# Turning the score maxima of an attention step with one 128x16 transpose, one place later in TensorE's order

## The edit

The maxima of a step lie in `neg_max` as 4 heads by 4 tiles of queries, so that all 16 columns are contiguous in the order in which the rows are wanted. One transpose turns them into 16 rows of 128, where four transposes made 4 rows of 512. The copy to `max_rows` is of 16x128, where it was 4x512, and each of the two DMAs reads 8 rows of 128 elements, where it read 2 rows of 512. In the first turn (k = 0) of a step the transpose stands behind the second maximum product, where it stood ahead of it.

```diff
-        neg_max = sb("neg_max", [P, G, C, HG])
-        max_rows = sb("max_rows", [HG, 2, S], F32R)
+        neg_max = sb("neg_max", [P, G, HG, C])
+        max_rows = sb("max_rows", [HG * C, 2, P], F32R)
...
                 for jj in range(2):
-                    sp.dma_start(q_stack[TILE * jj + MAX_ROW:TILE * jj + TILE, g].bitcast(F32),
-                                 max_rows[2 * jj:2 * jj + 2, g % 2, :].bitcast(F32)).then_inc(max_rows_loaded[g], 16)
+                    row = q_stack[TILE * jj + MAX_ROW:TILE * jj + TILE, g]
+                    sp.dma_start(row.bitcast(F32).rearrange("r pp (c t) -> r (pp c) t", c=C),
+                                 max_rows[2 * C * jj:2 * C * (jj + 1), g % 2, :].bitcast(F32)).then_inc(max_rows_loaded[g], 16)
...
-                nc.scalar.copy(max_rows[:, slot, :], ps[0:HG, 7, :]).then_inc(max_rows_ready, 1)
+                nc.scalar.copy(max_rows[:, slot, :], ps[0:HG * C, 7, 0:P]).then_inc(max_rows_ready, 1)
...
-                nc.vector.tensor_reduce(neg_max[:, g, qt, col:col + 1], ps[:, ring_bank(step, u), :], AX.X, ALU.max, negate=True).then_inc(max_taken, 1)
+                nc.vector.tensor_reduce(neg_max[:, g, col, qt:qt + 1], ps[:, ring_bank(step, u), :], AX.X, ALU.max, negate=True).then_inc(max_taken, 1)
...
-                for qt in range(C):
-                    last = nc.tensor.transpose(ps[0:HG, 7, chunk(qt)], neg_max[:, g, qt, :], ident[:])
-                last.then_inc(max_turned, 1)
+                of_heads = neg_max[:, g].rearrange("p h c -> p (h c)")
+                nc.tensor.transpose(ps[0:HG * C, 7, 0:P], of_heads, ident[:]).then_inc(max_turned, 1)
...
                     scores(n, step, 2 * k + 1)
+                    if has_max:
+                        max_scores(n + 2, step + 2, 2 * k + 1)
                     if k == 0 and has_next:
                         turn_max(n + 1, (g + 1) % G, None if first else n)
...
-                    if has_max:
-                        max_scores(n + 2, step + 2, 2 * k + 1)
                     if k == 1 and not first:
                         products(n - 1, (g - 1) % G, C - 1)
```

## What the kernel has to compute

```python
aperture, expression = sigmoid(x @ Wa + ba), sigmoid(x @ We + be)
inner, outer, v = heads(x @ Wi), heads(x @ Wo), heads(x @ Wv)      # 16 heads of width 8
attn = softmax(einsum('bhqd,bhkd->bhqk', inner, outer) / sqrt(8))
attn = attn * aperture_q * expression_k
attn = attn / (attn.sum(-1) + 1e-8)
converged = einsum('bhqk,bhkd->bhqd', attn, v)
# converged is rotated and scaled by head, and multiplied by Wout
```

## The kernel as it stood

| | |
|---|---|
| time, median of 3 runs | 489.17 us (488.62 to 490.08) |
| profiled execution, its time | 489.82 us |
| its span | 488.1 us |
| TensorE matmul, busy | 405.4 us (83%) |
| VectorE, busy | 386.9 us (79%) |
| ScalarE, busy | 236.1 us (48%) |
| chain that ended last, by engine | PE 60%, DVE 16%, issue 14%, ACT 7% |

### One profiled run, no edit

How to read it: one execution, slowest core, us unless ns; L and a number is a source line. 1 busy time by engine, 2 the same in 40 slices (tenths; PEclk the granted TensorE clock), 3 DMA queues, 4 the chain that set the end, 5 groups by cost and what they waited for, 6 DMA issues and landing times.

```text
span 488.1 us, 7791 instructions
## 1 busy us (share of the span) xinstructions
PE 405.4 (83%) x2252; PEld 217.5 (45%) x2252; DVE 386.9 (79%) x841; ACT 236.1 (48%) x439; POOL 54.5 (11%) x103
## 2 busy tenths in 40 slices
PE   2703999999778989999999999999987109999995
PEld 2600456776453543333333333334437003567764
DVE  6698948789789888888888888888536789578883
ACT  2400453332431267777777777777883103533322
POOL 5520002112000010000000000000005400012210
PEclk9999999999896579999999999999997558999998
DMA  6100002223077801111111111100200000021113
GB/s 175 45 0 0 1 1 66 64 64 86 10 283 226 310 36 45 46 44 48 42 49 49 48 40 51 50 16 2 66 1 0 0 0 2 1 64 61 38 31 86
DMA packets 25384, 27.48 MB, mean 56 GB/s; under 512 B 3729, under 2 KB 17041, under 8 KB 25297
## 3 DMA queue, kind: packets, MB, share of 16 engines
q1 hardware_dynamic: 25360, 27.20, 18.2%
HBM read 17.08 MB, written 9.98 MB: 55 GB/s over the span
## 4 chain that ended last, share of the span: by engine, by line
PE 60%; DVE 16%; issue 14%; ACT 7%; POOL 1%; DMA 1%; ACTq 0%; DVEq 0%; POOLq 0%
PE ps L1151 11%; PE ps L1161 10%; PE ps L1135 6%; PE ps L1037 5%; DVE probs L747 4%; ACT probs L598 3%; DVE neg_max L809 3%; PE ps L1052 3%; PE ps L1020 3%; PE ps L1022 3%; PE ps L1021 3%; PE ps L1053 3%; PE ps L962 2%; PE ps L1170 2%; PE ps L1143 2%
## 5 line engine op out<-in xcount | busy, mean ns | idle before, releaser
L809 DVE TENSOR_REDUCE neg_max<-ps 128x1 f32<-128x512 f32 x256 | 162.1, 680 | 19.9 <-PE ps L1135 19.4
L598 ACT ACTIVATE probs<-ps 128x512 f32<-128x512 f32 x256 | 136.9, 592 | 48.6 <-PE ps L1151 47.6
L1135 PE MATMUL ps<-stacks 63*128 63x512 f32 x256 | 103.5, 503 | 2.3 <-DVE neg_max L809 2.0
L1151 PE MATMUL ps<-stacks 64*128 64x512 f32 x256 | 88.5, 452 | 5.4 <-ACT probs L598 5.4
L1151 PEld LDWEIGHTS ps<-stacks 64*128 64x128 f32 x256 | 39.0, 189 | 73.4 <-ACT probs L598 65.1
L1161 PE MATMUL ps<-probs,v_ext 128*32 128x512 f32 x512 | 69.0, 611 | 0.0
L1135 PEld LDWEIGHTS ps<-stacks 63*128 63x128 f32 x256 | 42.3, 196 | 22.1 <-DVE neg_max L809 14.0
L524 ACT CAST stacks<-ps 128x512 fp32r<-128x512 f32 x32 | 17.2, 589 | 67.8 <-PE ps L1001 67.8
L770 DVE TENSOR_TENSOR vae_and_gates<-heads_out,ps 128x512 f32<-128x512 f32 x32 | 21.9, 686 | 21.2 <-ACT heads_out L532 18.8
L452 POOL TENSOR_TENSOR w_lo<-w_gu,w_hi 128x512 fp32r<-128x512 f32 x16 | 20.7, 1300 | 149.5 <-ACT w_hi L511 149.5
L747 DVE TENSOR_TENSOR probs<-slot_row,slot 128x1024 f16<-128x1024 f16 x32 | 36.5, 1216 | 0.1
(11 more groups left out here) (150 smaller groups left out, 554.5 us busy)
## 6 DMA issues: line engine op xcount, KB each, us to landing
stacks<-parts_dram SPq DMA_DIRECT2D x64, 128.0 KB, 2.4
parts_dram<-part_hi SPq DMA_DIRECT2D x8, 512.0 KB, 3.7
parts_dram<-part_lo SPq DMA_DIRECT2D x8, 512.0 KB, 5.1
w_gu<-in_L_ffn_Wg_dram SPq DMA_DIRECT2D x16, 128.0 KB, 2.1
w_gu<-in_L_ffn_Wu_dram SPq DMA_DIRECT2D x16, 128.0 KB, 2.2
wd_sb<-in_L_ffn_Wd_dram SPq DMA_DIRECT2D x16, 128.0 KB, 2.2
x<-in_L_attn_x_dram SPq DMA_DIRECT2D x4, 256.0 KB, 3.8
stacks<-k_rows_dram SPq DMA_DIRECT2D x2, 512.0 KB, 6.6
```

Of the source, the lines that this page charges most:

```text
L598: nc.scalar.activation(probs[:, u // HG, u % HG, :], ps[:, RING + ring_bank(step, u), :], ACT.Exp, scale=SCORE_SCALE).then_inc(probs_ready, 1)
L809: nc.vector.tensor_reduce(neg_max[:, g, qt, col:col + 1], ps[:, ring_bank(step, u), :], AX.X, ALU.max, negate=True).then_inc(max_taken, 1)
L1135: nc.tensor.matmul(ps[:, ring_bank(step, u), :], q_stack[rows, g, pp, chunk(qt)], k_stack[rows, g, pp, :], start=True, stop=True).then_inc ...
L1151: nc.tensor.matmul(ps[:, RING + ring_bank(step, u), :], k_stack[rows, g, pp, chunk(c)], q_stack[rows, g, pp, :], start=True, stop=True).th ...
```

## On the chip

The kernel now needs 1.5% less time.

The changed kernel takes 482.30 us (median of 4 runs, 482.08 to 483.71), the kernel before 489.31 us in the same comparison (488.62 to 490.08). The ratio is 0.9848, with a 95% interval from 0.9826 to 0.9870: 7.0 us less, faster by 1.5%. The profiled execution has a span of 480.8 us, where that of before had 488.1 us.

What follows compares the result with a forecast made beforehand. TensorE was taken to set the pace, with ScalarE on the chain near a step's start. Overlapping gains of 0.5 us in 15 steps, 7.5 us, were cut to 7.0 us: 482.2 us, between 479.0 and 485.8 us.

Steps and rivals of the forecast that it cites:

- Three transposes fewer free TensorE by 0.33 us a step: Attention, the turn of maxima on TensorE: three of four transposes go, each further one adding 0.11 us, TensorE free 0.33 us sooner.
- The copy is 0.27 us shorter for ScalarE: ScalarE's copy of the maxima, 128 elements a row for 512: 0.47 us to the next exponential becomes an estimated 0.2 us.
- On ScalarE 0.25 us of wait and 0.27 us of copy go: Start of a step: earlier score product and shorter copy save ScalarE 0.52 us, value products following; 0.5 us a step expected.
- The second maximum product ahead of the turn removes VectorE's idle time of 0.46 us: Start of a step: VectorE's 0.46 us idle behind the turn goes, and the turn's wait for the last maximum is filled.
- 15 steps of 0.5 us, and a little off for the last ones: Attention steps holding a turn: 7.5 us, less a little for VectorE's delays and last steps without maximum products; 7.0 us taken.
- A denser stream might cost TensorE its clock: TensorE in attention: denser products lower its granted clock of 1.00 for some steps, about 493 us; chance of slower 0.02.

## Review

### Why the prediction came out, and which of its steps did not

The kernel went from 489.31 to 482.30 us (ratio 0.9848, 0.9826 to 0.9870), and 482.2 us was forecast. The main cause is that TensorE makes one transpose a step for four: with that alone, the copy kept at 512 columns and the turn (the transpose of the maxima) kept in its old place, the kernel took 485.31 us beside 489.49 us, 4.2 of the 7.0 us. With four transposes put back into the changed kernel and nothing else, it took 484.81 us, 2.5 us more; that is less than 4.2 us because the new place then does a part of the same work. ScalarE's shorter copy gives most of the rest: alone it gave 487.87 us, 1.6 us. Both together, in the old place, took 482.31 us, as much as the whole change. The two alone add up to 5.8 us, and the two together gave 7.5 us beside their own 489.79 us, a difference that lies within the intervals of these times; from the first to the last transpose of the heads' outputs, where the attention steps lie, they gave 4.1 us, 1.7 us and, together, 5.9 us.

A step of the attention is seen here in two pieces: from its first score product to its first value products, and from there to the next value products. That the forecast came so close is in part luck, as the steps below show: sizes that were off made up for each other.

- **Three transposes fewer free TensorE by 0.33 us a step.** Right. With one transpose alone, the first piece fell from 2.08 to 1.77 us, by 0.31 us. All four kernels with one transpose stand at 1.77 or 1.78 us, whatever their copy and place: the fourth score product needs the bank that the first exponential reads, and in the changed kernel its weight load waits 0.21 us for that exponential.
- **The copy is 0.27 us shorter for ScalarE, from 0.47 us to an estimated 0.2 us.** The size was off, and not all of it counts. From the copy's start to the next exponential's it is 0.14 us now (254.19 to 254.33), so ScalarE is free 0.33 us sooner. But the kernel gains only 0.15 us by it, in the second piece: the copy of the heads' outputs, next but one on ScalarE, waits for value products on TensorE. With the copy of the maxima alone shortened, the heads' copy starts 1.14 us after the start of those products, where before it was 1.33 us; the products themselves last 1.06 us.
- **On ScalarE 0.25 us of wait and 0.27 us of copy go, 0.52 us, and the value products come forward by about as much; taken as 0.5 us a step.** Measured 0.46 us a step (11.93 to 11.47 us), and 0.31 and 0.15 us from the two parts alone. The sum was nearly right by luck, by way of two errors against each other: the first counted was 0.25 us of wait where 0.31 us are gained, and the second 0.27 us where 0.15 us are. What failed is that the value products would come forward by as much as ScalarE: they come 0.31 us sooner and no more, and with the short copy the heads' copy waits for them. In the kernel before, ScalarE did hold the chain from the copy of the maxima to the heads' copy; shortening the copy moves the chain to the value products.
- **The second maximum product ahead of the turn removes VectorE's idle time of 0.46 us and fills the turn's wait.** VectorE waits no more behind the first reduction of a step. The turn had no such wait on the chain: it stood behind TensorE's second score product, and it starts 0.66 us after the step's first score product in the kernel before and 0.67 us after it in the changed one. As a gain this step failed. With the turn back in its old place and the rest kept, VectorE waits 0.15 us there again and the kernel took 482.31 us, the same. By itself the new place does give 0.22 us a step (486.45 us beside 489.79 us), which the prediction did not count: it lets the second maximum product run beside the second score product, on different rows of TensorE's array. But that shortens the same first piece, which one transpose already brings down to 1.77 us.
- **15 steps of 0.5 us, and a little off for the last ones.** The total came out, its make-up less so. Of the 7.3 us between the spans of the two traces, 6.0 us lie between the first and the last turn of the heads' outputs, 1.5 us ahead of them and -0.2 us behind. Twelve of the 15 steps there gave 5.7 us (144.3 to 138.6 us between copies of the heads' outputs) and the last three only 0.3 us (32.7 to 32.4 us), far less than three times 0.5 us. Of the 1.5 us ahead, 0.4 us are older than the first reduction and not the change's, and 0.64 us come from a turn that the 15 steps leave out, the very first: its four transposes took 1.01 us, its one takes 0.37 us, at a granted clock of 0.50.
- **A denser stream might cost TensorE its clock.** It did not: the granted clock is 1.00 from 180 to 340 us in both traces.

The Trainium skill, ScalarE: Activation LUTs, section "What ACT_TABLE_LOAD costs", has an instruction of ScalarE grow by 0.833 ns for each element, with overlapping of neighbours by about 93 ns. The trace agrees: from 512 to 128 elements the copy fell from 557 to 238 ns, 0.83 ns for each, and the next exponential starts 0.09 to 0.10 us before the copy's end.

### What to carry to other kernels

Here small transposes cost TensorE by their number and not by the columns they turn, up to 16 at least (272 ns for 4 columns, 277 ns for 16): lay out small results so that one transpose takes them all, and the copy behind it gets shorter too. When parts of a change each shorten the stretch up to the same wait, they don't add (0.31 and 0.22 us alone, 0.31 us together): look for the wait that comes next (here an exponential, 0.21 us), and take the part that reaches it by itself. An idle time of an engine off the chain is not a gain to count, also where it disappears as foreseen.

### What the runs showed that I had not expected

- Moving the turn by one product gave 3.3 us (489.79 to 486.45 us) with no work taken away. The products between the turn and the value products then run in two pairs on different rows and last 0.66 us, where they took 0.89 us.
- The long copy costs 0.15 us a step with the turn in its old place (2.93 and 2.78 us) and 0.07 us in the new one (2.85 and 2.78 us). In the new place ScalarE's third exponential follows the second a little sooner: with one transpose, three take 1.57 us there and 1.63 us in the old place. That this is the cause is argued and not shown.
- The two DMAs of the rows, of eight rows of 128 elements for two of 512, take 1.33 us together in their queue where they took 1.20 us, and no wait in either trace is put down to them.
